# Maxima turned by transposes, one bias product, longer score lead and stacks loaded in halves

## The edit

Scores run 14 slots ahead of the exponentials, not 12. The maxima are turned by a transpose at the head of the slot, ahead of the scores. The bias, high part in row 0 and low part in row 32 of a tile that is zero elsewhere, is added by one product of 128 rows where there were two of one row. Stacked queries and keys are loaded in halves of eight heads, each with its semaphore. Saves of queries and keys come two slots and one slot later, the store of split weights four slots later. VectorE adds the residual one quarter of a slot earlier, and takes the statistics after it earlier as well; ScalarE takes the turned output ahead of its copies of `o_ps`.

```diff
-S_LAG, T_LAG = -12, -1
+S_LAG, T_LAG = -14, -1
+Q_STACK, K_STACK = (-22, -17), (-18, -17)
-RESIDUAL, STATS2, NORM2 = (27, 2), ((27, 3), (28, 2)), ((30, 0), (30, 2))
+RESIDUAL, STATS2, NORM2 = (27, 1), ((27, 2), (28, 0)), ((30, 0), (30, 2))
...
-            def stack(b, stacks, turn_, saved, stacked):
-                wait(sp, self_scored, H * (b.n - 1))
+            def stack(b, stacks, turn_, saved, stacked, half):
+                wait(sp, self_scored, H * (b.n - 2) + 8 * half + 8)
...
                 for hp in (0, 1):
-                    sp.dma_start(stacks[head_rows(hp, ROWS), b.par].rearrange("p a c n -> p a (c n)"),
-                                 turn_[b.par].rearrange("(a h) d m n -> h (d m) a n", h=2)[hp]).then_inc(stacked[b.par], 16)
+                    sp.dma_start(stacks[head_rows(hp, ROWS), b.par, 2 * half:2 * half + 2].rearrange("p a c n -> p a (c n)"),
+                                 turn_[b.par].rearrange("(a h) d m n -> h (d m) a n", h=2)[hp, :, 2 * half:2 * half + 2]
+                                 ).then_inc(stacked[b.par][half], 16)
...
-                    if n := due(b, h, -27):
+                    if n := due(b, h, -25):
                         save_q(n)
-                    if n := due(b, h, -22):
+                    if n := due(b, h, -21):
                         save_k(n)
-                    if n := due(b, h, -17):
-                        stack(n, qst, q_turn, q_saved, q_stacked)
-                    if n := due(b, h, -16):
-                        stack(n, kst, k_turn, k_saved, k_stacked)
+                    for half in (0, 1):
+                        if n := due(b, h, Q_STACK[half]):
+                            stack(n, qst, q_turn, q_saved, q_stacked, half)
+                        if n := due(b, h, K_STACK[half]):
+                            stack(n, kst, k_turn, k_saved, k_stacked, half)
...
-                    if n := due(b, h, 16):
+                    if n := due(b, h, 20):
                         store_weights(n)
...
+            def turn_maxima(b, h):
+
+                for j, slot in enumerate(NEG_SLOT):
+                    if n := due(b, h, slot):
+                        u = ctx_use(b, h)
+                        wait(pe, ctx_exp, u)
+                        pe.wait_ge(maxed, n.n * H + 4 * j + 4)
+                        last = pe.transpose(ctx_ps[0:8, NEG_AT:NEG_AT + 128], negall[:, 8 * j:8 * j + 8], ident[:])
+                        if not head_due(b, h, T_LAG):
+                            last.then_inc(ctx_scored, 1)
...
-                u = ctx_use(b, h)
-                if u is None:
-                    return
-                wait(pe, ctx_exp, u)
-                for j, slot in enumerate(NEG_SLOT):
-                    if m := due(b, h, slot):
-                        pe.wait_ge(maxed, m.n * H + 4 * j + 4)
-                        last = mm(ctx_ps[0:8, NEG_AT:NEG_AT + 128], negall[:, 8 * j:8 * j + 8], ident[:], True, True)
-                if bs:
-                    last = mm(ctx_ps[0:NC, 0:N], kst[rows, n.par, a, c, N:NK], qst[rows, n.par, a, c], True, True)
-                last.then_inc(ctx_scored, 1)
+                    u = ctx_use(b, h)
+                    wait(pe, ctx_exp, u)
+                    mm(ctx_ps[0:NC, 0:N], kst[rows, n.par, a, c, N:NK], qst[rows, n.par, a, c], True, True).then_inc(ctx_scored, 1)
...
-                        mm(dst, ones16[0:1, :], bp[:, 0, :], False, False)
-                        last = mm(dst, ones16[0:1, :], bp[:, 1, :], False, True)
+                        last = mm(dst, ones16[:], bp[:], False, True)
...
                 for h in range(H):
+                    turn_maxima(b, h)
                     scores(b, h)
                     turned_scores(b, h)
```

More of the change, by code:

```diff
@@ L195, in flamingo_block @@
         praw = sb("praw", [128, 2, 256])
-        braw = sb("braw", [1, 256])
+        braw = sb("braw", [33, 256])
         rout = sb("rout", [128, 2, 8])
@@ L201, in flamingo_block @@
         wp = sb("wp", [128, 2, 2, 256], F16)
-        bp = sb("bp", [1, 2, 256], F16)
+        bp = sb("bp", [128, 256], F16)
         tgx = sb("tgx", [128, 1])
@@ L337, in flamingo_block @@
         q_saved, k_saved = sem("q_saved"), sem("k_saved")
-        q_stacked = [sem("q_stacked0"), sem("q_stacked1")]
-        k_stacked = [sem("k_stacked0"), sem("k_stacked1")]
+        q_stacked = [[sem(f"q_stacked{par}{half}") for half in (0, 1)] for par in (0, 1)]
+        k_stacked = [[sem(f"k_stacked{par}{half}") for half in (0, 1)] for par in (0, 1)]
         max_saved = [sem("max_saved0"), sem("max_saved1")]
@@ L497, in save_k @@
                 sp.dma_start(to[:, 2], ks[:, 1].rearrange("p c n -> p (c n)")).then_inc(k_saved, 16)
-            def stack(b, stacks, turn_, saved, stacked):
-                wait(sp, self_scored, H * (b.n - 1))
+            def stack(b, stacks, turn_, saved, stacked, half):
+                wait(sp, self_scored, H * (b.n - 2) + 8 * half + 8)
                 settle(sp, sp_waits_over)
                 if not (isinstance(b.n, int) and b.n < 2):
-                    sp.wait_ge(ctx_scored, H * (b.n - 1) + EARLY)
+                    sp.wait_ge(ctx_scored, H * (b.n - 2) + 8 * half + 8 + EARLY)
                 settle(sp, sp_waits_over)
@@ L531, in _ @@
                     sp.dma_start(praw[r:r + 32, a // 2], wprojT[c * 128 + a * 32:c * 128 + a * 32 + 32]).then_inc(s_const, 16)
-            sp.dma_start(braw[:], b_proj.rearrange("(a n) -> a n", a=1)).then_inc(s_const, 16)
+            for r in (0, 32):
+                sp.dma_start(braw[r:r + 1], b_proj.rearrange("(a n) -> a n", a=1)).then_inc(s_const, 16)
             sp.dma_start(rout[:], router_w.rearrange("(k p) n -> p k n", p=128)).then_inc(s_const, 16)
@@ L636, in _ @@
             chain(pool.memset(seen[:], 0.0))
+            chain(pool.memset(bp[:], 0.0))
             chain(pool.memset(va[:], 1.0))
@@ L760, in _ @@
         def _(act):
-            act.wait_ge(s_const, 208)
+            act.wait_ge(s_const, 224)
             act.activation(tgx[:], tgx[:], ACT.Tanh).then_inc(s_tanh, 1)
@@ L803, in body @@
                         act.copy(v_view(n.par, 0, 2)[:, :, :, 0:D], misc[:].rearrange("p (t h d) -> p t h d", t=2, h=H)).then_inc(emptied, 1)
+                    if n := due(b, h, USES["o"] + 1):
+                        wait(act, o_split, n.n)
+                        take(n, "o", oT[:])
                     for a, slot in enumerate(OT_SLOT):
@@ L810, in body @@
                             act.copy(oTs[:, a % 2 * N:a % 2 * N + N], o_ps[:, a % 2 * N:a % 2 * N + N]).then_inc(ot_out, 1)
-                    if n := due(b, h, USES["o"] + 1):
-                        wait(act, o_split, n.n)
-                        take(n, "o", oT[:])
                     if n := due(b, h, USES["row"] + 1):
@@ L906, in scores @@
                     rows = head_rows(hp, ROWS)
-                    if s == 0:
-                        pe.wait_ge(q_stacked[b.par], 32 * (b.half + 1))
-                        pe.wait_ge(k_stacked[b.par], 32 * (b.half + 1))
+                    if s % 8 == 0:
+                        pe.wait_ge(q_stacked[b.par][s // 8], 32 * (b.half + 1))
+                        pe.wait_ge(k_stacked[b.par][s // 8], 32 * (b.half + 1))
                     for t in (0, 1):
@@ L1125, in _ @@
             dve.tensor_scalar(padrow[:, :, C], slot_num[:], float(T), None, ALU.add).then_inc(s_padrow, 1)
-            dve.wait_ge(s_const, 208)
+            dve.wait_ge(s_const, 224)
             link(dve.tensor_scalar(wraw[:, :, 0:256], wraw[:, :, 0:256], D ** -0.5, None, ALU.mult))
@@ L1130, in _ @@
                 link(dve.tensor_tensor(w[:, 1], src, w[:, 0], ALU.subtract))
-            link(dve.tensor_copy(bp[:, 0], braw[:]))
-            dve.tensor_tensor(bp[:, 1], braw[:], bp[:, 0], ALU.subtract).then_inc(s_made, 1)
+            for r in (0, 32):
+                link(dve.tensor_copy(bp[r:r + 1], braw[r:r + 1]))
+            dve.tensor_tensor(bp[32:33], braw[32:33], bp[32:33], ALU.subtract).then_inc(s_made, 1)
             dve.wait_ge(s_tanh, 2)
```

## What the kernel has to compute

```python
def _L0_xattn_ref(x, context, w_qkv, w_proj, b_proj):
    qkv = (x @ w_qkv.T).reshape(B, N, 3, H, D).transpose(2, 0, 3, 1, 4)
    q, k, v = (qkv[0], qkv[1], qkv[2])
    kv = context.reshape(B, N_c, 2, H, D).transpose(2, 0, 3, 1, 4)
    extra_k, extra_v = (kv[0], kv[1])
    k = jnp.concatenate([extra_k, k], axis=2)
    v = jnp.concatenate([extra_v, v], axis=2)
    attn = jnp.einsum('bhnd,bhmd->bhnm', q * scale, k)
    attn = jax.nn.softmax(attn, axis=-1)
    out = jnp.einsum('bhnm,bhmd->bhnd', attn, v)
    return out.transpose(0, 2, 1, 3).reshape(B, N, C) @ w_proj.T + b_proj

x = x + tanh(g_xattn[0]) * _L0_xattn_ref(_layernorm(x), ctx, w_qkv, w_proj, b_proj)
x = x + tanh(g_ffn[0]) * _L0_ffn_ref(_layernorm(x), router, gate_w, up_w, down_w)  # top 2 of 8 experts, with a capacity
```

## The kernel as it stood

| what | value |
|---|---|
| measured time, median of 3 runs | 2280.79 us (2276.05 to 2286.11) |
| profiled execution, its own time | 2290.55 us |
| its span | 2288.5 us |
| TensorE products busy (PE) | 2098.0 us, 92% |
| VectorE busy (DVE) | 1447.1 us, 63% |
| ScalarE busy (ACT) | 1067.7 us, 47% |
| GpSimd busy (POOL) | 842.6 us, 37% |
| transfers, mean | 109 GB/s |

### One profiled run, no edit

One profiled execution on the slowest core, in us unless ns is written; L12 is line 12 of the kernel. 1 busy time (PEld: TensorE's weight loads), 2 busy tenths in 40 slices (PEclk: granted clock), 3 DMA queues, 4 the chain that ended last, 5 costly groups with the idle time before them and its releaser, 6 DMA issues. The chain is left out here.

```text
span 2288.5 us, 59957 instructions
## 1 busy us (share of the span) xinstructions
PE 2098.0 (92%) x19217; PEld 1526.6 (67%) x19217; DVE 1447.1 (63%) x4596; ACT 1067.7 (47%) x2812; POOL 842.6 (37%) x933
## 2 busy tenths in 40 slices
PE   2999899899999999994995999999999999999998
PEld 1454445444454545442875888888888888888887
DVE  2577787777777777743884555555555555555554
ACT  0576666666666666641332333333333333333333
POOL 4455566666665666532003121121212121212112
PEclk9899999999999999955998999999999999999999
DMA  3566555555555655515003424242232331415122
GB/s 76 131 163 169 160 162 163 162 158 167 159 165 159 171 169 160 161 56 208 23 15 41 139 37 138 37 139 36 74 101 32 89 85 32 142 32 147 28 37 28
DMA packets 215648, 248.98 MB, mean 109 GB/s; under 512 B 56865, under 2 KB 198946, under 8 KB 215586
## 3 DMA queue, kind: packets, MB, share of 16 engines
q1 hardware_dynamic: 188994, 212.53, 32.1%
q0 software_dynamic: 26592, 35.67, 9.0%
HBM read 326.22 MB, written 101.22 MB: 187 GB/s over the span
## 5 line engine op out<-in xcount | busy, mean ns | idle before, releaser
L859 PE MATMUL pair<-eTh,wb 128*128 128x256 f16 x4544 | 683.6, 273 | 2.5 <-DVE eTl L1383 1.5
L846 ACT ACTIVATE sg<-pair 128x256 f32<-128x256 f32 x568 | 218.2, 384 | 713.4 <-PE pair L859 713.4
L1470 DVE TENSOR_TENSOR h<-sg,pair 128x256 f32<-128x256 f32 x568 | 239.3, 421 | 463.3 <-ACT sg L846 462.4
L1172 DVE TENSOR_REDUCE negall<-pair 128x2 f32<-128x666 f32 x512 | 426.5, 834 | 166.7 <-PE pair L859 165.5
L745 POOL DMA_INDIRECT out<-y,toki x130 | 202.1, 1554 | 837.4 <-DVE y L1393 785.5
L859 PEld LDWEIGHTS pair<-eTh,wb 128*128 128x128 f16 x4544 | 445.6, 99 | 53.8 <-DVE eTl L1383 1.9
L777 ACT ACTIVATE p<-self_ps 128x512 f32<-128x512 f32 x512 | 306.4, 598 | 322.3 <-PE self_ps L859 319.1
L859 PE MATMUL pair<-eTl,wb 128*128 128x256 f16 x2272 | 434.4, 273 | 0.0
L859 PE MATMUL o_ps<-wb,hh 128*128 128x256 f16 x1120 | 229.6, 273 | 22.5 <-DVE hl L1388 22.5
L859 PE MATMUL self_ps<-qst,kst 49*128 49x256 f16 x1024 | 211.8, 289 | 39.4 <-DMA qst<-max_turn 37.1
L859 PE MATMUL pair<-kst,qst 48*128 48x333 f16 x1024 | 243.8, 322 | 2.3 <-DVE negall L1172 2.0
(11 more groups left out here) (248 smaller groups left out, 3063.2 us busy)
## 6 DMA issues: line engine op xcount, KB each, us to landing
wb<-wsplit SPq DMA_DIRECT2D x73, 3072.0 KB, 11.8
wsplit<-wout SPq DMA_DIRECT2D x32, 768.0 KB, 6.6
xe<-slots SPq DMA_DIRECT2D x72, 260.0 KB, 2.7
kst<-k_turn SPq DMA_DIRECT2D x64, 252.0 KB, 5.2
qst<-q_turn SPq DMA_DIRECT2D x64, 192.0 KB
k_turn<-ks SPq DMA_DIRECT2D x32, 336.0 KB, 2.3
xb<-x SPq DMA_DIRECT2D x32, 256.0 KB, 3.6
q_turn<-qs SPq DMA_DIRECT2D x32, 256.0 KB, 2.2
```

Of the source, the lines that this page charges most:

```text
L846: act.activation(sg[:, c % 2], bank[c % 4 // 2][:, c % 2, 0:TS], ACT.Silu, scale=1.0 / WS).then_inc(silu_done, 1)
L859: return pe.matmul(out_, l, r, start=start, stop=stop, **kw)
L1172: last = dve.tensor_reduce(negall[:, at_:at_ + 2], bank[half][:, :, 0:NK], AX, ALU.max, negate=True)
L1470: dve.tensor_tensor(h32[:, c % 2], sg[:, c % 2], bank[c % 4 // 2][:, c % 2, TS:2 * TS], ALU.mult).then_inc(mult_done, 1)
```

## Forecast, written ahead of the run

The prediction took TensorE to bound the attention stage, with the expert stage untouched. Maxima 41, bias 13 and waits 12 us summed to 66 us, so 2281 would become 2215 us, range 2188 to 2243.

## Measured

Change in run time: -3.6%.

The kernel with the change takes 2197.2 us (median of 4, 2189.4 to 2199.3), against 2278.4 us for the kernel before in the same comparison: a ratio of 0.9635 with a 95% interval of 0.9596 to 0.9673, about 81 us less by the medians and 74 to 92 us by the interval. The profiled execution has a span of 2187.1 us. It is the shortest of its four, and the execution profiled for the kernel before (2290.55 us) was longer than all four that were timed, so the two spans differ by 101 us, more than the medians do.

A forecast was written before the change was run, and what follows sets the result against it.

The forecast's parts named there:

- The expert stage, put at about 1150 us: The stage after attention: predicted to last about 1150 us and to be untouched by the change.
- TensorE is the bound, so time taken off it comes off the end: Attention stage: TensorE busy 337 and 339 us of two 370 us stretches, VectorE 283; savings on TensorE shorten the kernel.
- A maximum costs 0.49 us, its transpose 0.10 to 0.25 us; 41 us in all: Slots with a maximum: one transpose at the head frees about 0.32 us each, 4 in each of 32 batches.
- Bias 13 us: Bias: one 128-row product replaces two one-row products; 0.11 us product and 0.10 break saved, over 64 halves.
- Waits: 12 us net: TensorE's attention-stage waits, about 72 us: halved stacks, later saves, earlier residual remove some; shorter slots and more transfers offset.
- The wait for the residual was expected to fall: TensorE's wait for the residual, 15.5 us in 740 us: the earlier residual should take some away.
- The way to the other side: In-order transfer queue: four more transfers a batch more than double waits for maxima and stacks; about 2295 us; slower 0.03.

## Looking back

### Why the prediction was right, and why for the wrong reason

The predicted 2215 us, with a range of 2188 to 2243 us, held the measured 2197.2 us, and the direction was right. The account behind it was not. Of the 66 us forecast, 54 stood on work taken off TensorE (the maxima 41, the bias 13), which alone gave nothing and 10 us; the 12 us for waits stood for what gave 80. That the sum still came out within 15 us is luck. The expert stage, put at about 1150 us, lasts 1233 us in both kernels; as nothing in it changed, that slip costs nothing.

**Main cause.** The gain comes from moving one transfer. The kernel before issued the 768 KB store of split expert weights, on the one sync queue, 0.43 us ahead of the 2 KB load of the maxima's rows for which TensorE's turned scores wait. With that store issued four slots later and nothing else changed, the kernel took 2211.1 us instead of 2272.4 us (0.9720, interval 0.9686 to 0.9754), 56 to 71 us of the 81 us. With the saves of queries and keys later as well, in another comparison, it took 2198.8 us against 2277.8 us (0.9643, interval 0.9592 to 0.9694), all of the gain.

At the place read in the trace, TensorE could go on only 6.2 us after the load's issue, and the store itself has a median of 6.6 us from issue to landing; without the store ahead TensorE went on 3.2 us after the issue and did not have to wait. The Trainium skill, page "DMA: Bandwidth & Descriptors", section "Two DMAs through the same engine are not ordered", says that within one queue of a DMA engine descriptors start in order. By that rule a small load behind a large store starts late whatever its size, and 6.2 us against 3.2 us agree with it. No run tells this order apart from the two simply sharing the transfer engines, which the store keeps busy.

**"TensorE is the bound, so time taken off it comes off the end": failed.** It was read from a busy share of 91 to 92% in each stretch of 370 us. That share included work stretched by the low clock, and the batch hung each time on a transfer whose duration does not shrink with the slots. With the store alone moved the share of the first stretch was 94%, and it held 3592 products instead of 3314. With the maxima alone turned at the head of the slot (one slot of the schedule for each head), the kernel took 2289.4 us against 2278.8 us (1.0037, interval 1.0003 to 1.0071). TensorE's wait for the rows rose from 30.3 to 39.2 us in 740 us, and the clock fell from 0.96 to 0.94.

**"A maximum costs 0.49 us, its transpose 0.10 to 0.25 us; 41 us in all": the slots did so, the kernel did not.** In a kernel whose store and saves had been moved first, turning the maxima at the head made each slot with a maximum 0.34 to 0.49 us shorter and the slots ahead of them, where the transposes now run, 0.10 to 0.19 us longer. That frees 1.14 us a batch, 36 us in all, near the 41 predicted. But most of it came back as waits: the slots with turned outputs grew by 0.40, 0.31 and 0.12 us, where the rows of maxima were late again (0.33 us a slot) and where the context scores' weight loads waited for ScalarE's copy of the maxima (0.30 and 0.28 us); the slot that waits for the residual grew by 0.14 us. Left are 0.17 us a batch, about 5 us, and the timed runs resolve none of it: 2195.0 us against 2198.8 us, from different comparisons. The breaks of 0.27 and 0.22 us around the old product are seen, and the Trainium skill, page "TensorEngine Tiling (Array Packing)", section "Key Properties", says that a change of tiling mode drains TensorE. Here the products on both sides use 49 rows and the one between 128, and the trace agrees as far as the breaks go; that the mode changes there is inferred from the rows.

**"Bias 13 us": about right in size, not borne out in its path.** The bias product alone gave 10 us (2270.2 us, 0.9957, interval 0.9936 to 0.9978). But in its trace the 0.43 us a batch saved in the two slots with projections came back as 0.48 us in the slot behind them, which waits for the residual. Where the 10 us come from stays open. On top of the new schedule, maxima and bias together gave no clear gain: 2199.9 us with the schedule alone, 2197.2 us with all, again from different comparisons.

**"Waits: 12 us net": the term that was far too small.** The new schedule (longer lead, halved stacks, later saves and store, earlier residual) without the new maxima and bias gave 80 us (2199.9 us, 0.9648). Two things were left out. First, the wait for the maxima's rows would vanish rather than shrink: 37.1 us in the whole kernel before, none after. Second, about half of these waits (21 between 200 and 800 us, with eleven windows of 10 us below 0.97) go with work at a lower clock: at one place TensorE waited 2.88 us and then ran five microseconds at 0.51 of its clock. Between 200 and 800 us the clock was 0.96 in the kernel before and 1.00 with the store alone moved. An estimate from that: 4% of the 810 us from 200 us to the last reduction of maxima at 1010 us is 32 us. With the store alone moved 5.8 us of the 37.1 us of waits were left, so 31 us went; 32 and 31 give 63 us, within the 56 to 71 us measured.

**The wait for the residual was expected to fall and doubled**, from 15.5 to 32.0 us in 740 us, though VectorE adds the residual a quarter of a slot earlier. With the bias product alone it was 27.9 us and with the schedule alone 20.9 us: what shortens the slots with projections lengthens the wait behind them.

**The way to the other side**, that four more transfers a batch on the in-order queue would cost 80 us, did not come about. The queue was the right place to look, but for what stands ahead of the urgent transfer, not for how many there are. Longer lead and halved stacks alone gave 10 us (2268.2 us) and left 20.8 us of wait for the rows; the later saves alone gave 9 us (2261.4 us) and left 20.5 us. Both ease the same wait. Once store and saves have moved, the longer lead and the halves add nothing that these runs resolve (2198.8 us without them, 2199.9 us with the whole schedule).

### What to carry to other kernels

When an engine that is 90% busy still shows a regular wait for a small transfer, list what the issuing queue sent in the microseconds before it, with sizes: a large store that nobody waits for belongs behind the small load, not ahead of it. Price such a wait with the low clock that follows it, which here, by the estimate above, about doubled it. A saving on the busy engine is worth its size only once such a wait, which does not shrink with it, has been removed, and even then the next wait may take it, as the residual's and the maxima's rows did here: follow the saving from slot to slot before counting it.

### What the runs showed of the hardware that was not expected

In the places shown, TensorE went on 6.2 us after the issue of a 2 KB load that stood 0.43 us behind a 768 KB store on the same queue, and 3.2 us after it, without waiting, where that store did not stand ahead; 888 KB of stack loads stood ahead of it in both. In the window of 425 to 430 us of the kernel before the mean DMA share was 1.05, with 259 GB/s moved, so all 16 engines were taken.

The store itself gained too: its median from issue to landing was 6.6 us before, 4.0 us with the store alone moved and 4.1 us in the kernel after.

The length of a wait alone did not tell whether the clock fell: in the kernel before it stayed at 1.00 behind the wait of 1.27 us at 430.98 us, while the five microseconds behind the wait of 0.95 us that ended at 700.07 us were granted 0.50.

In the window of 285 to 290 us of the kernel before, granted 0.51, the 24 values products took 2.79 us, where they take 1.50 or 1.51 us at full clock, 1.86 times as long.
